# First row pass of a GAT layer: the per-head weighting of the gathered rows on ScalarE instead of VectorE

## The diff under test

`act` multiplies each gathered row for h = 4 too, with one instruction for each head's 64 features (four for a row), all five rows of a turn ahead of that turn's guest tiles. VectorE's multiplication of the row (`weigh`) is gone; the rest of VectorE's program keeps its order. For h = 1 ScalarE's instructions are the same as before.

```diff
-                if h == 1:
-                    for i in range(t * EU, t * EU + EU):
-                        act.wait_ge(S["exp"], b + 1)
-                        act.mul(msg[:, i % NM, 0:D], msg[:, i % NM, 0:D], w[:, b % 2, 0, i % NB:i % NB + 1]).then_inc(S["mul"], 1)
+                for i in range(t * EU, t * EU + EU):
+                    act.wait_ge(S["exp"], b + 1)
+                    for k in range(h):
+                        part = msg[:, i % NM, k * F:(k + 1) * F]
+                        o = act.mul(part, part, w[:, b % 2, k, i % NB:i % NB + 1])
+                    o.then_inc(S["mul"], 1)
                 guest_steps(rows_work.scalar_tile, rows_work.scalar_rest, act, t)
...
-            def weigh(i):
-                if i % NB == 0:
-                    weights(i // NB)
-                if h > 1:
-                    rows_i = msg[:, i % NM, 0:D].rearrange("p (h f) -> p h f", h=h)
-                    v.tensor_tensor(rows_i, rows_i, w[:, i // NB % 2, :, i % NB:i % NB + 1].to_broadcast([P, h, F]), ALU.mult)\
-                        .then_inc(S["mul"], 1)
-
             scores(0)
             for i in range(ET):
                 n = i % (NS * EU)
                 if i % NB == NB - EU and i // NB + 1 < len(batches):
                     scores(i // NB + 1)
-                weigh(i)
+                if i % NB == 0:
+                    weights(i // NB)
                 v.wait_ge(S["mul"], i + 1)
```

## What the kernel has to compute

```python
def gat_layer(h, W, a_src, a_dst, src, dst, concat):      # called with 4 heads, then with 1
    hp = (h @ W.T).reshape(n, nh, nf)
    e = (hp[src] * a_src).sum(-1) + (hp[dst] * a_dst).sum(-1)
    e = jnp.where(e > 0, e, NEG_SLOPE * e)
    e_max = jax.ops.segment_max(e, dst, num_segments=n)
    ex = jnp.exp(e - e_max[dst])
    e_sum = jax.ops.segment_sum(ex, dst, num_segments=n)
    alpha = ex / (e_sum[dst] + 1e-16)
    out = jax.ops.segment_sum(hp[src] * alpha[..., None], dst, num_segments=n)
```

## Baseline

| what | value |
|---|---|
| median time of 3 runs | 4792.92 us (4785.94 to 4794.37) |
| the profiled execution's own time | 4779.54 us |
| its span | 4777.6 us |
| mean granted TensorE clock (of 1) | 0.865 |
| busy over the span: PE / DVE / ACT / POOL | 72% / 61% / 33% / 41% |
| weighting of the rows, h = 4 (L1208, VectorE) | 235 instructions, 99.2 us busy, first start 2505.8 us, last 2891.6 us |
| weighting of the rows, h = 1 (L1142, ScalarE) | 235 instructions, first start 3221.0 us, last 3635.4 us |

### Profiler output for the unedited kernel

How to read it: one execution, slowest core, us unless ns; L and a number is a source line. 1 busy time by engine, 2 the same in 40 slices (tenths; PEclk the granted TensorE clock), 3 DMA queues, 4 the chain that set the end, 5 groups by cost and what they waited for, 6 DMA issues and landing times. The chain is left out here.

```text
span 4777.6 us, 51441 instructions
## 1 busy us (share of the span) xinstructions
PE 3426.2 (72%) x14805; PEld 2537.6 (53%) x14805; DVE 2903.3 (61%) x8282; ACT 1559.5 (33%) x3628; POOL 1958.8 (41%) x1953
## 2 busy tenths in 40 slices
PE   6867656657988999687759985977662000699998
PEld 5655535544665666444437774866551000656666
DVE  7889948861133122499958996758776998800001
ACT  2268833331122122377743331323332000022221
POOL 0066647777750000377747630027542442022221
PEclk9977768878999999899979997989996555599999
DMA  7889868743135122488957754768885887021110
GB/s 245 289 301 321 295 177 271 245 158 110 36 90 157 36 63 63 141 284 278 274 183 235 230 169 166 245 215 301 294 279 206 283 282 234 10 74 59 59 53 29
DMA packets 302140, 888.49 MB, mean 186 GB/s; under 512 B 64870, under 2 KB 113355, under 8 KB 296737
## 3 DMA queue, kind: packets, MB, share of 16 engines
q1 hardware_dynamic: 203200, 637.69, 38.9%
q0 software_dynamic: 93184, 221.17, 16.5%
q10 hardware_dynamic: 5472, 26.15, 1.3%
HBM read 452.11 MB, written 442.68 MB: 187 GB/s over the span
## 5 line engine op out<-in xcount | busy, mean ns | idle before, releaser
L1693 PE MATMUL m_py<-m_w,m_ht 128*112 128x256 f32 x1856 | 405.4, 379 | 0.0
L1677 PE MATMUL m_ph<-m_xt,m_w 128*128 128x448 f32 x928 | 367.4, 555 | 36.4 <-ACT m_xt L1726 28.1
L979 POOL DMA_INDIRECT e_msg<-t_z,k_lane_i x235 | 245.2, 1043 | 335.3 <-POOLq L92 227.0
L1848 POOL DMA_INDIRECT d_yg<-t_y,k_from x160 | 168.5, 1053 | 502.8 <-POOLq L92 454.1
L1693 PEld LDWEIGHTS m_py<-m_w,m_ht 128*112 128x112 f32 x1856 | 326.1, 177 | 69.9
L2509 DVE TENSOR_TENSOR n_yt<-n_py,n_b 128x1024 f32<-128x1024 f32 x20 | 24.5, 1225 | 530.5 <-PE n_py L2474 530.5
L1731 ACT ACTIVATE m_ht<-m_ph,m_b 128x448 f32<-128x448 f32 x224 | 133.2, 635 | 642.4 <-PE m_ph L1677 418.7
L1750 DVE TENSOR_SCALAR m_ht<-m_ph,m_b 128x448 f32<-128x448 f32 x224 | 145.5, 680 | 296.6 <-PE m_ph L1677 294.8
L2296 PE MATMUL s_pc<-s_cnt,k_ones 128*128 128x7 f32 (+1 forms) x26 | 7.7, 368 | 437.1 <-DVE s_cnt L2318 400.8
L1100 POOL DMA_INDIRECT e_msg<-t_hp,k_src_pos x235 | 243.3, 1035 | 136.3 <-DVE e_run L1222 71.3
L1743 DVE TENSOR_TENSOR m_yt<-m_py,m_b 112x1024 f32<-112x1024 f32 x56 | 68.3, 1220 | 376.7 <-PE m_py L1693 375.5
(11 more groups left out here) (405 smaller groups left out, 8965.2 us busy)
## 6 DMA issues: line engine op xcount, KB each, us to landing
t_sums<-e_run SPq DMA_DIRECT2D x94, 660.0 KB, 3.9
t_sel<-g_row SPq DMA_DIRECT2D x40, 1026.0 KB
f_s<-t_sums SPq DMA_DIRECT2D x47, 660.0 KB
t_hp<-f_hp SPq DMA_DIRECT2D x47, 645.0 KB, 3.3
t_sums<-e_run SPq DMA_DIRECT2D x47, 645.0 KB, 5.6
t_slots<-h_blank ACTq DMA_DIRECT2D x38, 672.0 KB
m_xe<-t_slots SPq DMA_DIRECT2D x56, 448.0 KB, 5.0
t_y<-m_yt SPq DMA_DIRECT2D x56, 448.0 KB
```

The lines of the kernel that those rows point to most:

```text
L979: pool.indirect_dma_start(msg[:, i % NM, :], None, table, bass.IndirectOffsetOnAxis(ap=C["lane_i"][:, i, 0:1], axis=0)).then_inc(g_in[i % ...
L1677: i = pe.matmul(ph[f % 2][:, 0:NW], w1[:, k, c_, f * P:(f + 1) * P], xt[:, c_, :], start=(c_ == 0), stop=(c_ == KC - 1))
L1693: i = pe.matmul(py[b][0:R, j, :], ht[:, b, f, j * R:(j + 1) * R], w2[:, k, f, :], start=(f == 0), stop=(f == FC - 1))
L1848: pool.indirect_dma_start(yg_t[:, g % NY, j, :], None, T["y"], bass.IndirectOffsetOnAxis(ap=C["from"][:, g * J + j:g * J + j + 1], axis=0))\
```

## A guess before measuring

TensorE and VectorE were taken as nearly full before; ScalarE's block then stalls both, making a turn 3.5 + 6.4 = 9.9 us instead of 8.7. With score waits 99 us lost, some 10 for the clock: 4900 us, range 4850 to 4945.

## Measured

Slower: a run takes 3.5% more time than it did.

| kernel | median us | ratio to before, 95% interval |
|---|---|---|
| before | 4793.65 (4785.94 to 4795.94, 4 runs) | 1 |
| changed | 4958.74 (4957.89 to 4962.35, 4 runs) | 1.0349 [1.0331, 1.0367] |

The change costs 165 us. The direction is the one forecast, the size is not: 107 us were forecast, and the time lies above the range.

The account below looks back on a forecast made before the run.

Parts of the forecast that it names:

- What binds the stretch: Guest's stretch before: TensorE 300.9 and VectorE 298.1 us busy of 325, ScalarE 127.5; ScalarE's block breaks the alternation.
- The rest of the turn behind the block, 6.4 us: Guest's turn after ScalarE's multiplications: copy 0.4, matmul 1.1, bias add 0.5, two tiles at 1.95, exponential 0.5: 6.4 us.
- The block, 3.5 us: ScalarE ahead of a turn's tiles: 64-column multiplications at 0.15 to 0.2 us, 0.7 us a row, 3.5 us a turn.
- The wait for the next batch's scores, 5 us once in four turns: Once in four turns ScalarE's block also waits for the next batch's scores, now exposed, about 5 us.
- The last seven turns, without guest, about nothing: In the last seven turns, which have no guest, the change was to alter about nothing.
- The granted clock, some 10 us: TensorE's granted clock, 0.99 before, may fall with its gaps, losing some 10 us more.
- The sum: Guest's stretch: 44.6 instead of 34.7 us a batch, ten batches, 99 us lost; some 10 us more for the clock.
- The other side, 4750 us: Blocks hide behind TensorE's backlog, turns run at 7.8 us, VectorE's relief felt last: about 4750 us; chance of faster 0.05.

## Review

### Why the prediction was wrong in size

**The main cause of the measured outcome.** ScalarE's program puts the 20 small multiplications of a turn in one block ahead of the turn's tiles, and the guest's chain needs ScalarE's copy to go on. The block takes 4.87 us, and TensorE waits for the copy behind it in each of 40 turns, 179.6 us in all against 45.3 us before. With the block cut to 2.09 us, by one 256-wide multiplication a row that gives all heads the weight of the first, the kernel took 4815.76 us. The same multiplications spread between the tiles, one row ahead, took 4770.16 us, 189 us less than the changed kernel's 4958.74. The block put into the kernel before, on data that nobody uses, took 4969.09 us in one run. So neither the amount of work on ScalarE nor the hand-over of the rows makes the loss, but the block's place and its length there.

**What binds the stretch: right.** The forecast called TensorE and VectorE nearly full before, and ScalarE's room useless because of the order. After, all three had idle time, with TensorE busy for 69%, ScalarE for 60% and VectorE for 45% of the guest's stretch.

**The rest of the turn behind the block, 6.4 us: right at full clock.** The forecast added up the copy, the product, the bias add, two more tiles and an exponential before the next block can start. In two neighbouring turns the first product behind the block starts at 2681.95 and 2693.07 us: 11.12 us apart, and 4.87 us of block leave 6.25.

```profile
2669.15 1.13 PE L696 MATMUL q_pk<-q_wk,q_tr 128*128 128x256 f32 x4 [3.05 <-ACT q_tr L732]
2672.21 1.70 PE L696 MATMUL q_pk<-q_wk,q_tr 128*128 128x256 f32 x4
...
2681.95 1.13 PE L696 MATMUL q_pk<-q_wk,q_tr 128*128 128x256 f32 x4 [3.05 <-ACT q_tr L732]
2684.01 1.03 PE L696 MATMUL q_pk<-q_wk,q_tr 128*128 128x256 f32 x4
...
2693.07 1.14 PE L696 MATMUL q_pk<-q_wk,q_tr 128*128 128x256 f32 x4 [3.05 <-ACT q_tr L732]
2696.15 1.69 PE L696 MATMUL q_pk<-q_wk,q_tr 128*128 128x256 f32 x4
```

**The block, 3.5 us: the step that failed.** It was priced at 0.15 to 0.2 us for a 64-wide multiplication; measured are 332 ns each, 0.243 us back to back, 4.87 us for 20. The missing 1.37 us a turn are 55 us in 40 turns, more than the range allowed on this side. The price was taken from a slope through two unlike forms. The 84-column exponential (273 ns) is called without a per-partition bias or scale; the 256-column one (508 ns) takes its bias from a column with one value a partition, as the multiplication takes its scale. With such an operand 64 columns take 332 ns, longer than 84 columns without one. The same multiplication takes 493 ns for 256 columns: four times the columns cost only 1.5 times as much. By these two, an estimate, some 280 of the 332 ns do not depend on the columns. The Trainium skill, "ScalarE: Activation LUTs", section "What ACT_TABLE_LOAD costs", gives for an ACTIVATE with one per-partition pointer operand about 280 ns + 0.833 ns a column, and an overlap of about 93 ns back to back. By it the estimate would be 333 ns, 240 ns in a row and 4.8 us a block; this trace's 332 and 243 ns agree. That the block's length is what counts was tested by shortening it: with one 256-wide multiplication a row it took 2.09 us and the kernel 4815.76 us, 143 us less.

**The wait for the next batch's scores, 5 us once in four turns: nearly right.** Ten times ScalarE waits for the scores of a batch of 20 rows before it can start the block, 36.3 us in all, and TensorE's gap is then 6.97 us instead of 3.05: 3.9 us a batch.

```profile
2709.79 2.08 PE L696 MATMUL q_pk<-q_wk,q_tr 128*128 128x256 f32 x4 [6.97 <-ACT q_tr L732]
```

**The last seven turns, without guest, about nothing: right.** From the last `q_k` to the last row's sum it is 41.2 us before and 38.8 us after.

**The granted clock, some 10 us: mis-sized too.** In the rows above, where the second product of a turn takes 1.70 us instead of 1.03, the next turn begins 12.80 us later instead of 11.12. With unread products that fill TensorE's gap the clock of the stretch was 0.98 and the kernel took 4921.28 us, 37 us less. The Trainium skill, "TensorE: Matmul & The Clock Gate", section "HAM oscillation — how this bites in real kernels", describes a kernel whose bursts of matmuls, cut by waits for a DMA, find the clock lowered at every burst. This trace agrees in part: for waits on another engine the granted clock was 0.88 in the changed kernel's stretch and 0.99 before, but it did not fall in every turn.

**The sum.** Forecast were 99 us plus 10 for the clock. At full clock four turns with one wait for scores take 4 x 11.12 + 3.92 = 48.4 us, and ten such batches 484 us, where the guest's turns took 342.6 us before: 141 us lost. Against the 99 forecast that is 55 more for the block and 11 less for the waits for scores; the other terms come to 2 less. The guest's turns took 525.1 us in the changed kernel, so 41 us are left for the matmuls at the lower clock, where 10 were forecast. With the gap filled the guest's turns took 484.9 us, and 37 us of the kernel's time came back. The 182.5 us that the guest's turns grew are about the 179.4 us between the two profiled spans. The medians differ by 165 us only, as the profiled execution of the kernel before (4779.54 us) was 14 us faster than its median.

**The other side, 4750 us: it came near in another order.** The forecast named, as the way to a gain, that the blocks hide and TensorE keeps its pace of 1.95 us a tile. In the changed kernel it does not; with the multiplications spread between the tiles its products started 1.95 us apart (at 2641.55, 2643.50 and 2645.45 us), and the time was 4770.16 us.

**What stays open.** With the multiplications spread, the median is 20 us lower than before (4770.16 against 4790.58 us), but the guest's 40 turns are only 5 us shorter. The two profiled spans differ by 9 us (4768.6 and 4777.6), and about 5 of these lie ahead of the stage already: its first running sum starts at 2501.0 us instead of 2506.2. So these traces show a gain of some 5 us in the stage, and not where the rest of the 20 comes from.

### What to carry to other kernels

Before work moves to an engine with idle time, look at what that engine does for the chain that sets the pace, and where in its program the new work stands: a block of length L ahead of a copy that another engine waits for costs up to L a turn, even at 60% busy, while single pieces placed where the engine would wait anyway are nearly free. Price a narrow instruction from one of the same form, operands included, and not by its columns. If a change opens idle time on TensorE, add the slow matmuls behind each gap to the sum.

### What the runs showed of the hardware

Two things stand out. A 64-wide ScalarE multiplication with a per-partition scale takes 332 ns, against 493 ns for a 256-wide one: splitting a row by heads raises its cost from 0.42 to 0.97 us (2.09 and 4.87 us for five rows). And a gap of only 3.05 us on TensorE was followed in some turns by matmuls at the lower clock (1.87 us for four of `q_pa`, 1.03 us elsewhere) and in others not: of the three neighbouring turns shown, two had a slow product and one had none. With the gap cut to 0.89 us the products shown all ran at full clock. The length of the gap alone does not tell: in the run with the multiplications spread between the tiles, a gap of 2.13 us was followed by four `q_pa` matmuls of 1.92 us, and with unread matmuls ahead of it a gap of 2.22 us was followed by four of 1.03 us. First the run with the multiplications spread, then the one with the filled gap:

```profile
2663.35 1.84 PE L696 MATMUL q_pk<-q_wk,q_tr 128*128 128x256 f32 x4 [2.13 <-ACT q_tr L732]
2664.98 1.92 PE L703 MATMUL q_pa<-q_x,q_k 128*128 128x257 f32 x4
```

```profile
2643.60 1.13 PE L697 MATMUL q_pk<-q_wk,q_tr 128*128 128x256 f32 x4 [2.22 <-ACT q_tr L736]
2644.57 1.03 PE L704 MATMUL q_pa<-q_x,q_k 128*128 128x257 f32 x4
```
